# Layer 1's expert tiles: weights brought per tile, product kept transposed, shared products between the groups

## The edit

The gate and up weights are no longer held in SBUF: the queue of SyncE brings the 128 KB of a tile's expert into one of four buffers, waiting for the product of the tile four earlier, and issues the stores of results in the same order of instructions, two groups late. The product is computed with the weights stationary, as two matmuls of 128x128, so it comes out with the width on the partitions and needs no transpose and no ScalarE copy ahead of the down product; the down product follows three tiles behind instead of four. At the start of each of the groups 1 to 8, TensorE does one shared product, in two banks of PSUM that the transposes had, and ScalarE and VectorE do its silu and its gate; 12 of the 32 remain behind the loop.

```diff
+MID = 8
     def bank_g(self, k):
+        if 0 <= k - EARLY * FCS < MID:
+            return self.banks[4]
     def bank_u(self, k):
+        if 0 <= k - EARLY * FCS < MID:
+            return self.banks[5]
...
+        elif EARLY * FCS <= k < EARLY * FCS + MID:
+            pe.wait_ge(self.m_ready, k)
...
+LAG_D = 3
...
             def _(sp):
-                for dst, name in ((M.wgu1, "wgu1"), (M.wdn1, "wdn1")):
-                    sp.dma_start(dst[:], D[name]).then_inc(ld_experts, 16)
+                sp.dma_start(M.wdn1[:], D["wdn1"]).then_inc(ld_experts, 16)
...
-                for q in range(NS // GT):
+                def store_rows(q):
                     sp.wait_ge(y_ready, (q + 1) * GT)
                     sp.dma_start(rows_out[:, q * GT:(q + 1) * GT, :], y[q % 2]).then_inc(stored[q % 2], 16)
+                sp.wait_ge(disp.expert_ready, 1)
+                for j in range(NS):
+                    if j % GT == 0:
+                        fetch(nc, M, mybir.EngineType.SP, expert, j, E)
+                    if j >= RING:
+                        sp.wait_ge(mm1_done, j - RING + 1)
+                    sp.dma_start(w1[j % RING][:], D["wgu1"][:, bass.ds(expert[j], 1), :].rearrange("p o f -> p (o f)")).then_inc(w1_in[j % RING], 16)
+                    if j % GT == GT - 1 and j // GT >= 2:
+                        store_rows(j // GT - 2)
+                store_rows(NS // GT - 2)
+                store_rows(NS // GT - 1)
...
             def _(act):
-                    if LAG_T <= k < NS + LAG_T:
-                        j = k - LAG_T
-                        act.wait_ge(g_T, j + 1)
-                        if j >= RING:
-                            act.wait_ge(mm2_done, j - RING + 1)
-                        act.activation(gT[j % RING][:], ps2[j % 2][:, 0:P], ACT.Copy).then_inc(gT_ready, 1)
+                for j in range(NS):
+                    if (j + 1) % GT == 0 and (j + 1) // GT <= MID:
+                        shared.silu(act, EK + (j + 1) // GT - 1)
+                    act.wait_ge(mm1_done, j + 1)
+                    if j >= 2:
+                        act.wait_ge(g_ready, j - 1)
+                    act.activation(sg[j % 2][:], ps1[j % 2][:, 0:P], ACT.Silu).then_inc(silu_done, 1)
...
             def _(dve):
-                    if LAG_Y <= k < NS + LAG_Y:
-                        j = k - LAG_Y
+                    if LAG_D <= k < NS + LAG_D:
+                        j = k - LAG_D
...
+                    if k % GT == 0 and 1 <= q <= MID:
+                        shared.gate(dve, EK + q - 1)
...
                 for c in range(EARLY, NC):
                     for f in range(FCS):
-                        shared.gate(dve, c * FCS + f)
+                        if c * FCS + f >= LAST:
+                            shared.gate(dve, c * FCS + f)
...
             def _(pe):
+                        if 1 <= q <= MID:
+                            shared.up(pe, EK + q - 1)
...
-                        pe.matmul(ps1[j % 2][:, 0:2 * F1], xT[j // GT % 2][:, j % GT, :], M.wgu1[:, bass.ds(expert[j], 1), :],
-                                  start=True, stop=True).then_inc(mm1_done, 1)
+                        pe.wait_ge(w1_in[j % RING], 16 * (j // RING + 1))
+                        for f in range(2):
+                            mm = pe.matmul(ps1[j % 2][:, f * P:(f + 1) * P], w1[j % RING][:, f * P:(f + 1) * P], xT[j // GT % 2][:, j % GT, :],
+                                           start=True, stop=True)
+                        mm.then_inc(mm1_done, 1)
...
-                        if j >= 2:
-                            pe.wait_ge(gT_ready, j - 1)
-                        pe.transpose(ps2[j % 2][:, 0:P], g[j % RING][:], M.ident[:]).then_inc(g_T, 1)
-                    if LAG_Y <= k < NS + LAG_Y:
-                        j = k - LAG_Y
-                        pe.wait_ge(gT_ready, j + 1)
...
-                        pe.matmul(psY[j % 2][:, 0:P], gT[j % RING][:], M.wdn1[:, bass.ds(expert[j], 1), :],
+                        pe.matmul(psY[j % 2][:, 0:P], g[j % RING][:], M.wdn1[:, bass.ds(expert[j], 1), :],
                                   start=True, stop=True).then_inc(mm2_done, 1)
...
                 for c in range(EARLY, NC):
                     for f in range(FCS):
-                        shared.up(pe, c * FCS + f)
+                        if c * FCS + f >= LAST:
+                            shared.up(pe, c * FCS + f)
```

More of the change, by code:

```diff
@@ L1808, in phase_ffn1 @@
                                                        n.sem("e_silu_done"), n.sem("g_ready"))
-        g_T, gT_ready, mm2_done, y_ready = n.sem("g_T"), n.sem("gT_ready"), n.sem("mm2_done"), n.sem("y_ready")
+        mm2_done, y_ready = n.sem("mm2_done"), n.sem("y_ready")
+        w1_in = [n.sem(f"w1_in{i}") for i in range(RING)]
         stored = [n.sem(f"stored{i}") for i in range(2)]
@@ L1814, in phase_ffn1 @@
         psT, psL = banks[0:2], banks[2]
-        psX, ps1, ps2, psY = banks[0:2], banks[2:4], banks[4:6], banks[6:8]
+        psX, ps1, psY = banks[0:2], banks[2:4], banks[6:8]
         neg = n.sb("neg", [P, NT])
@@ L1824, in phase_ffn1 @@
         routed = [room[:, NS - NT + (4 + i) * GT:NS - NT + (5 + i) * GT, :] for i in range(2)]
-        sg = [n.sb(f"sg{i}", [P, F1]) for i in range(2)]
-        g = [n.sb(f"g{i}", [P, F1]) for i in range(RING)]
-        gT = [n.sb(f"gT{i}", [P, P]) for i in range(RING)]
+        sg = [n.sb(f"sg{i}", [P, P]) for i in range(2)]
+        g = [n.sb(f"g{i}", [P, P]) for i in range(RING)]
+        w1 = [n.sb(f"w1_{i}", [P, 2 * F1]) for i in range(RING)]
         hrows = M.hrows0
         EK = EARLY * FCS
+        LAST = EK + MID
         def row_tile(k):
@@ L1845, in _ @@
                 rows_out = M.result1.rearrange("(s p) e -> p s e", p=P)
-                for q in range(NS // GT):
+                expert = {}
+                def store_rows(q):
                     sp.wait_ge(y_ready, (q + 1) * GT)
                     sp.dma_start(rows_out[:, q * GT:(q + 1) * GT, :], y[q % 2]).then_inc(stored[q % 2], 16)
+                sp.wait_ge(disp.expert_ready, 1)
[9 more added lines that the diff above has]
+                store_rows(NS // GT - 1)
                 for c in range(NC):
@@ L1933, in _ @@
                     shared.silu(act, k)
[L1934 to L1937, removed]
-                        if j >= 2:
-                            act.wait_ge(g_ready, j - 1)
-                        act.activation(sg[j % 2][:], ps1[j % 2][:, 0:F1], ACT.Silu).then_inc(silu_done, 1)
-                    if LAG_T <= k < NS + LAG_T:
-                        j = k - LAG_T
-                        act.wait_ge(g_T, j + 1)
-                        if j >= RING:
-                            act.wait_ge(mm2_done, j - RING + 1)
-                        act.activation(gT[j % RING][:], ps2[j % 2][:, 0:P], ACT.Copy).then_inc(gT_ready, 1)
-                for k in range(EK, NC * FCS):
+                for j in range(NS):
[5 more added lines that the diff above has]
+                    act.activation(sg[j % 2][:], ps1[j % 2][:, 0:P], ACT.Silu).then_inc(silu_done, 1)
+                for k in range(LAST, NC * FCS):
                     shared.silu(act, k)
@@ L2006, in _ @@
                 shared.finish(dve, EARLY - 1)
-                for k in range(NS + LAG_Y + 1):
+                for k in range(NS + LAG_D + 1):
                     q = k // GT
@@ L2018, in _ @@
                         if j >= RING:
-                            dve.wait_ge(g_T, j - RING + 1)
-                        dve.tensor_tensor(g[j % RING][:], ps1[j % 2][:, F1:2 * F1], sg[j % 2][:], ALU.mult).then_inc(g_ready, 1)
-                    if LAG_Y <= k < NS + LAG_Y:
-                        j = k - LAG_Y
+                            dve.wait_ge(mm2_done, j - RING + 1)
+                        dve.tensor_tensor(g[j % RING][:], ps1[j % 2][:, P:2 * P], sg[j % 2][:], ALU.mult).then_inc(g_ready, 1)
+                    if LAG_D <= k < NS + LAG_D:
+                        j = k - LAG_D
                         dve.wait_ge(mm2_done, j + 1)
@@ L2106, in _ @@
                 pe.wait_ge(disp.expert_ready, 1)
-                pe.wait_ge(ld_experts, 16 * 2)
-                for k in range(NS + LAG_Y + 1):
+                pe.wait_ge(ld_experts, 16)
+                for k in range(NS + LAG_D + 1):
                     q = k // GT
                     if k < NS and k % GT == 0:
+                        if 1 <= q <= MID:
+                            shared.up(pe, EK + q - 1)
                         pe.wait_ge(got[q % len(got)], 16 * GT * (q // len(got) + 1))
@@ L2119, in _ @@
                         if j % GT == 0:
[L2120 to L2124, removed]
+                            fetch(nc, M, mybir.EngineType.PE, expert, j, E)
                             pe.wait_ge(xT_ready, j // GT + 1)
@@ L2129, in _ @@
                             pe.wait_ge(shared.u_out, EK)
```

(18 more changed lines are left out.)

## What the kernel has to compute

```python
logits = hidden @ router_w.T                                  # 4096 x 16
top_vals, top_idx = jax.lax.top_k(logits, 1)
scores = sigmoid(scatter of top_vals, -inf elsewhere)
routed_in = hidden[None] * scores.T[:, :, None]
gate, up = jnp.split(jnp.einsum('nth,nhf->ntf', routed_in, gate_up_proj), 2, axis=-1)    # F = 128
routed_out = jnp.einsum('ntf,nfh->nth', up * silu(gate), down_proj)
expert_sum = routed_out.sum(axis=0)
shared = silu(hidden @ shared_gate_w.T) * (hidden @ shared_up_w.T) @ shared_down_w.T     # SF = 512
x = x + gb * (shared + expert_sum)
```

## The kernel as it stood

| what | before |
|---|---|
| time, median of 3 runs | 1238.84 us (1236.54 to 1241.08) |
| the profiled execution's own time | 1236.27 us |
| its span | 1234.2 us |
| PE, DVE, ACT, POOL busy over the span | 1059.6, 959.1, 782.0, 318.0 us |
| granted TensorE clock, mean | 0.928 |
| tiles' loop: first product, first shared product behind it | 1110.8, 1171.9 us |
| PE busy from 1100 to 1160 us, four stretches of 15 us | 12.79, 13.41, 11.99, 9.55 us |
| DMA share in the same stretches | 0.17, 0.42, 0.41, 0.74 |
| median time to landing: gathers of rows, stores of tiles' results | 2.7 to 3.3, 2.5 us |

### One profiled run, no edit

The page is one execution under the profiler, slowest core; times in us unless marked ns, Lnnn a source line. Parts: engine busy times, 40 slices in busy tenths (PEclk is TensorE's granted clock), DMA queues, the critical chain, the costliest instruction groups (busy, mean ns, idle before and its releaser), DMA issues. The chain is left out here.

```text
span 1234.2 us, 22927 instructions
## 1 busy us (share of the span) xinstructions
PE 1059.6 (86%) x8587; PEld 477.2 (39%) x8588; DVE 959.1 (78%) x1504; ACT 782.0 (63%) x1568; POOL 318.0 (26%) x462
## 2 busy tenths in 40 slices
PE   6486589937667899999999999999999988988797
PEld 4466457723322122222222222222222237656555
DVE  7876734436867999999999999999999808675445
ACT  4253123313432399999999999999999975643321
POOL 4422064844742000000000000000000015037363
PEclk9797689967887699999999999999999999899999
DMA  8101022122999011122210221110110000224522
GB/s 291 71 18 35 20 58 65 32 77 35 216 152 211 10 23 13 33 33 34 32 27 10 33 34 33 33 26 11 33 33 3 3 2 13 121 85 105 73 65 81
DMA packets 88356, 70.39 MB, mean 57 GB/s; under 512 B 42132, under 2 KB 72084, under 8 KB 87480
## 3 DMA queue, kind: packets, MB, share of 16 engines
q1 hardware_dynamic: 83384, 58.96, 20.9%
q0 software_dynamic: 4864, 9.97, 4.3%
HBM read 41.44 MB, written 27.39 MB: 56 GB/s over the span
## 5 line engine op out<-in xcount | busy, mean ns | idle before, releaser
L1377 DVE TENSOR_REDUCE mx<-p_psA 128x1 f32<-128x1024 f32 x512 | 585.2, 1214 | 8.3 <-PE p_psA L1525 8.3
L1457 ACT ACTIVATE p_pt<-p_psS 128x512 f32<-128x512 f32 x1024 | 548.2, 597 | 36.8 <-PE p_psS L1547 17.1
L1560 PE MATMUL p_acc<-p_pt,V 128*32 128x256 f32 x4096 | 327.9, 392 | 15.5 <-ACT attn L1448 13.8
L1525 PE MATMUL p_psA<-K,Q 48*128 48x512 bf16 x1024 | 319.1, 394 | 8.7 <-DVE mx L1377 7.1
L1547 PE MATMUL p_psS<-Q,K 51*128 51x512 bf16 x1024 | 309.6, 384 | 0.0
L1560 PEld LDWEIGHTS p_acc<-p_pt,V 128*32 128x32 f32 x4096 | 82.0, 108 | 210.5 <-ACT p_pt L1457 110.4
L1295 POOL TENSOR_TENSOR mr<-zeros,mx 128x16 f32<-128x16 f32 x32 | 7.1, 221 | 546.0 <-DVE mx L1377 546.0
L1525 PEld LDWEIGHTS p_psA<-K,Q 48*128 48x128 bf16 x1024 | 57.1, 95 | 231.1 <-DVE mx L1377 195.2
L1547 PEld LDWEIGHTS p_psS<-Q,K 51*128 51x128 bf16 x1024 | 62.8, 93 | 18.1 <-ACT p_pt L1457 12.6
L958 ACT ACTIVATE f_h1T<-f_mod_ps 128x512 f32<-128x512 f32 x40 | 23.9, 597 | 58.2 <-PE f_mod_ps L1058 58.2
L997 DVE TENSOR_TENSOR f_h<-f_bank,b 128x512 f32<-128x512 f32 x40 | 27.6, 691 | 37.3 <-PE f_bank L1050 37.3
(11 more groups left out here) (309 smaller groups left out, 1484.1 us busy)
## 6 DMA issues: line engine op xcount, KB each, us to landing
Q<-q_rows SPq DMA_DIRECT2D x32, 192.0 KB, 4.6
K<-k_rows SPq DMA_DIRECT2D x32, 192.0 KB, 5.2
w<-in_w SPq DMA_DIRECT2D x2, 2048.0 KB, 11.9
hrows<-h SPq DMA_DIRECT2D x8, 512.0 KB, 3.2
k_rows<-p_part SPq DMA_DIRECT2D x8, 512.0 KB, 6.4
q_rows<-p_part SPq DMA_DIRECT2D x4, 768.0 KB, 6.9
result<-f_shared_kept SPq DMA_DIRECT2D x12, 256.0 KB, 2.5
result<-f_y SPq DMA_DIRECT2D x10, 256.0 KB, 2.3
```

The costliest lines, as they stand in the source:

```text
L1377: dve.tensor_reduce(mx[v % 2][:, h, qt:qt + 1], psA[t][:], AX.X, ALU.max).then_inc(a_max, 1)
L1457: act.activation(pt[s % 2][:, head_at(s, j), :], psS[k % 3][:], ACT.Exp, scale=INV_SCALE).then_inc(s_out, 1)
L1525: mm = pe.matmul(psA[t][:, c * 512:(c + 1) * 512], Q[g % NBUF][rows, pair, q0:q0 + P], K[g % NBUF][rows, pair, c * 512:(c + 1) * 512], sta ...
L1560: mm = pe.matmul(acc[VW * h:VW * (h + 1), cols], V[g % NBUF][:, kc, h * (HD + 1):h * (HD + 1) + VW], pt[s % 2][:, h, cols], start=(kc == 0 ...
```

## Timing with the edit

Change in run time: +0.70%.

The changed kernel took 1248.45 us (median of 10 runs, 1244.82 to 1251.78) against 1240.63 us for the kernel before, timed beside it: a ratio of 1.0070, with a 95% interval of 1.0050 to 1.0089. It is slower by 0.7%, where a gain of 3.8 us was forecast.

A forecast was written before the change was run, and what follows sets the result against it. GpSimd's gathers were taken to bound the tiles' loop and TensorE the part behind it. A gain of 4.4 us behind, less 0.6 us for a later loop end, gave 3.8 us: 1235.0 us, range 1229 to 1244 us.

The forecast's parts named there:

- a gain of 3.8 us: Whole kernel: 4.4 us won behind the tiles' loop, with the loop ending 0.6 us later; 1235.0 us predicted.
- The gain behind the loop: Behind the tiles' loop: eight shared products, 13.8 us of TensorE, leave; gathers back bound the end, so only 4.4 us gained.
- The loop ends 0.6 us later: Tiles' loop: net delay of its end, with weights' traffic against the last tiles' saved transpose and copy; 0.6 us.
- 1.6 us on the weights' traffic: End of the tiles' loop: 6.3 MB of weights added to DMA engines already full when the last gathers land; 1.6 us lost.
- 1 us off for the missing transpose: Last tiles of the loop: they lose the transpose and copy, about 1 us of latency saved.
- The groups can catch up: Tiles' loop: TensorE's 5.1 us a group against 5.0 us of gathers; groups 9 to 11, without shared product, catch up.
- The way to the other side: Tiles' loop: held groups and late landings make the kernel slower, 1243 us; slower by over 0.3% had chance 0.23.
- a shared product that holds each group: Tiles' loop: held 1 us longer than the gathers over eight groups, less 3 us slack; loop ends 5 us later.
- weights that land late among the gathers: End of the tiles' loop: slow landings of a tile's weights among the gathers cost 4 us more.

## Review

### Why the prediction was wrong

The kernel became slower by 0.70% (1248.45 us against 1240.63 us), and the main cause is the traffic of the gate and up weights: 48 loads of 128 KB, 6.3 MB, brought in during the tiles' loop over DMA engines that were already slow at its end. With those loads left out after the fourth tile (the later tiles use what lies in the buffers), and all else as in the changed kernel, it took 1239.48 us, a ratio to the kernel before of 1.0007 instead of 1.0070, so the loads cost 0.63%, about 7.8 us. What remains without them is no gain either: the loop was still 4.5 us longer than before, and TensorE now takes longer for a group of tiles that has a shared product with it than GpSimd does for its gathers.

The table reads one profiled run of each kernel, in us from GpSimd's first gather of rows. TensorE starts a group of four tiles with its transposes; groups are counted from 0 to 11, and the first gather back marks the stored end of the loop.

| kernel | group 8 starts | group 11 starts | first gather back |
|---|---|---|---|
| before | 50.2 | 70.1 | 80.2 |
| changed | 58.3 | 79.8 | 91.2 |
| changed, without the weights' loads | 56.9 | 73.9 | 84.7 |
| changed, without shared products in the loop | 51.6 | 80.9 | 90.3 |
| changed, each empty lane gathers its own row | 57.0 | 69.7 | 80.9 |
| before, each empty lane gathers its own row | 51.0 | 65.2 | 75.2 |

**The gain behind the loop: the size near, the mechanism half right.** The forecast was that eight shared products of 13.8 us could bring no more than 4.4 us there, as the gathers back bound the end. From the first gather back to the end the profiled runs went from 59.4 to 55.3 us, 4.1 us; the other runs with the eight products in the loop won 2.4 to 4.0 us, and without any shared product between the groups it was 59.3 us. But it was not the last gather back that bound the end. It and TensorE's last product come almost together, and the chain that ended last went through TensorE: it stood idle for 11.1 us behind the loop, because VectorE takes the gates of its next products only after two chunks of gathered rows have been added, and it resumed at a granted clock of 0.50 (two passes in 2.07 us; further on they take 0.86 us). That two different bounds lie so close is luck.

**The loop ends 0.6 us later: wrong, and this decided it.** The forecast put 1.6 us on the weights' traffic and took 1 us off for the missing transpose. From the first gather of rows to the first gather back the time rose from 80.2 to 91.2 us, by 11.0 us. With the loads left out it was 84.7 us, so 6.5 us of it belong to the weights, four times what the prediction allowed; the other 4.5 us are the next step. The prediction gave no working for its 1.6 us and saw the engines as full only when the last gathers land. The stretches of the profile showed otherwise: in the kernel before the engines' share was 0.73 and 0.85 from 1148 to 1164 us, at some 70 GB/s, before any weights were added, and with the loads left out of the changed kernel it was 0.84 and 0.97 from 1154 to 1170 us. By the table the loads cost 1.4 us up to group 8 and 5.1 us behind it, in that slow end. Loads issued there landed in a median of 4.9 us, and the chain that ended last has pieces of 7.4 and 10.2 us for them. The Trainium skill, DMA: Bandwidth & Descriptors, section "Issuing engines are not separate DMA queues", says that transfers started by different engines run on the same 16 DMA engines and interleave. The trace agrees: when only the rows that GpSimd's gathers read were altered, the median landing of SyncE's loads in this part fell from 4.9 to 3.1 us.

**More room ahead did not help.** Twelve buffers of weights instead of four took TensorE's waits on them from 7.6 to 2.8 us and left the time where it was (1246.44 us, ratio 1.0060): the loads landed later, 4.2 us instead of 3.1 us, and the stores became the wait.

**Why the engines were slow at the end.** A third of the tiles' lanes are empty, and all of them gathered row 0 of one table. With each empty lane reading the row of its own number, the changed kernel took 1240.54 us (ratio 1.0022) and the kernel before 1235.14 us (ratio 0.9959). It is a cost of about 0.4 to 0.5% in either kernel. In the profiled runs it also made the weights' loads dear: from the start of group 8 to the first gather back the changed kernel took 32.9 us, 27.8 us without the loads, and 23.9 us with all the loads and the rows spread. The times don't show that the change itself costs less with spread rows: it is 0.63% there and 0.70% with row 0, each within 0.2 to 0.3%.

**The groups can catch up: wrong.** The prediction had a group at 5.1 us of TensorE against 5.0 us of gathers, with groups 9 to 11 making up the difference. It left out that TensorE starts the loop late: its first transposes come 13.8 us after the first gather in both kernels, when the rows of two groups are already in. In the kernel before it works this off and then waits for gathers, 10.4 us in all. In the changed kernel its transposes never waited for one. The starts of groups 1 and 2, before and then changed:

```profile
1112.87 0.60 PE L2115 MATMUL f_bank<-ident,h 128*128 128x128 f32 x4
1116.74 0.60 PE L2115 MATMUL f_bank<-ident,h 128*128 128x128 f32 x4
```

```profile
1120.44 0.60 PE L2140 MATMUL f_bank<-ident,h 128*128 128x128 f32 x4
1125.72 0.60 PE L2140 MATMUL f_bank<-ident,h 128*128 128x128 f32 x4
```

A group takes 3.87 us there and 5.28 us here, so TensorE, and no longer GpSimd, paces the loop. It reaches group 8 at 56.9 us without any loads, 6.7 us after the kernel before. A group without a shared product takes it 3.6 us, which would catch up, but then a store of results of 7.4 us stands in the chain. That is where the forecast gain went: with the weights' loads left out the loop was still 4.5 us longer than before, and the part behind it only 2.4 us shorter. Issuing the stores as soon as their results were ready changed neither the loop (84.5 us) nor, beyond the noise, the time (ratio 0.9995). That the shared products cause the lag at group 8 is shown, with the loads in both kernels: 58.3 us with them, 51.6 us without. That they alone cause the 4.5 us at the loop's end is argued from this lag; a kernel without loads and without shared products was not tried.

**The way to the other side** was named: a shared product that holds each group, 5 us, and weights that land late among the gathers, 4 us, 1243 us in all, with a chance of 23%. Both came, at 4.5 and 6.5 us. They don't simply add, and the shared products alone are not the slowdown: with the loads kept and no shared product in the loop the kernel took 1250.33 us (ratio 1.0092), and the loop 90.3 us against 91.2 us. TensorE was early at group 8 there and then had to wait (17.9 us for loads over the whole loop, and VectorE 10.1 us for stores).

What stays open is the last store of results. It landed in 3.9 to 4.2 us in every run with shared products between the groups, the ones without loads too, and in under 3 us in the others; why was not tested. With spread rows the loop of the changed kernel is 5.7 us longer than that of the kernel before (80.9 against 75.2 us). As much of it, 6.0 us, is there when group 8 starts, and the changed kernel without any loads is as late there, so it goes with TensorE's 5.28 us rather than with traffic; what the loads alone cost with spread rows was not tried.

### What to carry to other kernels

Before moving an operand from SBUF to a load per tile, read the DMA share by stretches, beside the GB/s: a high share at a low rate means that engine time is the scarce thing, and a load added there can cost far more than its bytes suggest, in late gathers and late stores as well (6.5 us here, where 1.6 us was put down). If a gather has padding, give the empty lanes different rows: that alone was worth 0.4% here. Work moved into gaps is free only while the pacer stays the pacer; compare the new time of a round with the old pace (5.28 against 5.0 us), ask how far the engine is behind when the rounds begin (its first transposes came 13.8 us after the first gather), and remember that what stands behind can't start before the last round's data is stored.

### What the runs showed of the hardware

Gathers in which many lanes read the same DRAM row use the DMA engines far longer than their bytes suggest. Between 1156 and 1164 us of the kernel before the share was 0.85 for 69 GB/s; with the rows spread it was 0.25 for 71 GB/s in the stretch that corresponds, 1162 to 1170 us. In the changed kernel the same step took the stretch from 1162 to 1170 us from 0.95 for 111 GB/s to 0.77 for 222 GB/s. Ordinary loads and stores from another queue are caught in it: a 128 KB load landed in up to 9.1 us there, and in at most 3.9 us with the rows spread.
